# A token mixer's complex factor moved to GpSimd, its sums split in two, and weight pieces converted at other places in an attention kernel on 8 cores

## What was changed

GpSimd makes the complex factor (`coefficients`), ahead of two of its casting loads; the last four casts come after its products. The coarse sines stand ahead of the fine roundings on ScalarE. The sums go by real parts, then imaginary parts, in half chunks of all 128 partitions, copied by ScalarE alone; VectorE's fine cosine product stands behind `gre`. The first keys and values take the high halves of the inputs first. In the attention one part of ScalarE's even step and several weight pieces change place.

```diff
-WO_TAIL = {(-1, "t"): [(0, 0, 0)], (0, "kvB"): [(0, 0, 1)], (0, "t"): [(0, 1, 0), (0, 1, 1)], (0, "s"): [(0, 2, 0), (0, 2, 1)],
-           (0, "v"): [(0, 3, 0)], (1, "qa"): [(0, 3, 1)], (1, "pt"): [(1, 0, 0), (1, 0, 1)]}
+WO_TAIL = {(-1, "t"): [(0, 0, 0)], (0, "kvB"): [(0, 0, 1), (0, 1, 0)], (0, "t"): [(0, 1, 1)], (0, "s"): [(0, 2, 0), (0, 2, 1)], (0, "v"): [(0, 3, 0)], (1, "qa"): [(0, 3, 1)], (1, "pt"): [(1, 0, 0), (1, 0, 1)]}
...
-    pH = lambda q, hh: m.bank[2 * (q % 2) + hh][own(hh)].rearrange("p (j c a) -> p j c a", j=CHUNK, c=SEQS)
+
+    pH = lambda q, i: m.bank[(2 * q + i) % 3][:, 0:HALF // 2].rearrange("p (j c a) -> p j c a", j=PART, c=SEQS)
...
-    fineP = [m.bank[i][:].rearrange("p (j n) -> p j n", j=CHUNK) for i in (1, 2, 4, 5)]
+    fineP = [m.bank[i][:].rearrange("p (j n) -> p j n", j=CHUNK) for i in (7, 1, 2, 0)]
     preP, pimP = (m.bank[i][:].rearrange("p (j n) -> p j n", j=HJ) for i in (4, 5))
     cosP = lambda q: m.bank[6 + q % 2][:].rearrange("p (j n) -> p j n", j=CHUNK)
-    q2P = lambda q: m.bank[6 + q % 2][:].rearrange("p (j c a) -> p j c a", j=CHUNK, c=SEQS)
+    q2P = m.bank[3][:].rearrange("p (j c a) -> p j c a", j=CHUNK, c=SEQS)
 
...
+    def coefficients(pool):
+
+        g = nc.gpsimd
+        count = [0]
+
+        def step(*pairs):
+            for out, x, y, op in pairs:
+                last = g.tensor_tensor(out, x, y, op).then_inc(p_link, 1)
+            count[0] += len(pairs)
+            pool.wait_ge(p_link, count[0])
+
+        ar, ai, w, den, den2, n1, n2, n3, n4, fr, fi = (small[:, i, :] for i in range(11))
+        pool.wait_ge(dec_done, 1)
+        pool.wait_ge(coarse_trig, 1)
+        step((ai, s1[:, :, COARSE], d1[:, :, COARSE], ALU.mult), (ar, c1[:, :, COARSE], d1[:, :, COARSE], ALU.mult))
+        g.tensor_scalar(ar, ar, 1.0, None, ALU.subtract).then_inc(p_link, 1)
+        count[0] += 1
+        pool.wait_ge(den_ready, 1)
+        step((n2, ai, w, ALU.mult), (n3, ai, la, ALU.mult))
+        step((n1, ar, la, ALU.mult), (n4, ar, w, ALU.mult))
+        step((n1, n1, n2, ALU.add), (n3, n3, n4, ALU.subtract))
+        step((fr, n1, den, ALU.mult), (fi, n3, den, ALU.mult))
+        pool.wait_ge(c_in, 16)
+        frb, fib = (t.unsqueeze(2).broadcast_to([P, HJ, SEQS]) for t in (fr, fi))
+        step((prod[:, 0], cs[:, 1], fib, ALU.mult), (cf[:, 0], cs[:, 0], frb, ALU.mult),
+             (prod[:, 1], cs[:, 1], frb, ALU.mult), (cf[:, 1], cs[:, 0], fib, ALU.mult))
+        g.tensor_tensor(cf[:, 0], cf[:, 0], prod[:, 0], ALU.subtract)
+        g.tensor_tensor(cf[:, 1], cf[:, 1], prod[:, 1], ALU.add).then_inc(coeffs, 1)
...
+        def sums(q, i, w, e, first):
+
+            for jj in range(PART):
+                j = q * CHUNK + i * PART + jj
+                for hh in range(HH):
+                    last = nc.tensor.matmul(pH(q, i)[own(hh), jj].rearrange("p c a -> p (c a)"), e[own(hh), j, :],
+                                            w[own(hh), j].rearrange("p c a -> p (c a)"), start=(first and jj == 0), stop=not first,
+                                            skip_group_check=True)
+            return last
+
         for q in range(CHUNKS):
             pe.wait_ge(g_re, q + 1)
+            pe.wait_ge(fine_re, q + 1)
+            for i in range(2):
+                positive(pe, m.h_copied, 2 * q + i - 2)
+                sums(q, i, gre, c2, True)
             pe.wait_ge(g_im, q + 1)
-            pe.wait_ge(fine_re, q + 1)
             pe.wait_ge(fine_im, q + 1)
-            for hh in range(HH):
-                positive(pe, m.h_copied[hh], q - 1)
-            for jj in range(CHUNK):
-                j = q * CHUNK + jj
-                for i, (w, e) in enumerate(((gre, c2), (gim, s2))):
-                    for hh in range(HH):
-                        last = nc.tensor.matmul(pH(q, hh)[:, jj].rearrange("p c a -> p (c a)"), e[own(hh), j, :],
-                                                w[own(hh), j].rearrange("p c a -> p (c a)"), start=(i == 0), stop=(i == 1),
-                                                skip_group_check=True)
-            last.then_inc(h_done, 1)
+            for i in range(2):
+                sums(q, i, gim, s2, False).then_inc(h_done, 1)
...
-        positive(act, g_re, q - 1)
-        positive(act, g_im, q - 1)
+        positive(act, fine_re, q - 1)
         a(cosP(q), c2[:, chunk(q), :], ACT.Sin, bias=m.halfpi[:], scale=-2 * PI).then_inc(fine_trig, 1)
...
-    def copy(act, q, hh):
-        act.wait_ge(h_done, q + 1)
-        dst, src = copied(q, hh)
-        a(dst, src, ACT.Copy).then_inc(m.h_copied[hh], 1)
-
-    def copy_dve(dve, q, hh):
-        dve.wait_ge(h_done, q + 1)
-        if q:
-            dve.wait_ge(m.h_copied[hh], q)
-        dst, src = copied(q, hh)
-        nc.vector.tensor_copy(dst, src).then_inc(m.h_copied[hh], 1)
+    def copy(act, q, i):
+        act.wait_ge(h_done, 2 * q + i + 1)
+        js = slice(q * CHUNK + i * PART, q * CHUNK + (i + 1) * PART)
+        a(m.hT.rearrange("p a (c j) -> p j c a", c=SEQS)[:, js], pH(q, i), ACT.Copy).then_inc(m.h_copied, 1)
...
-        def factor(q):
-
-            v.tensor_tensor(q1, outer(0, q), inner(preP, q), ALU.mult)
+        def cosine(q):
             dve.wait_ge(fine_trig, q + 1)
             dve.wait_ge(dec_done, q + 2)
             v.tensor_tensor(c2[:, chunk(q), :], cosP(q), d2[:, chunk(q), :], ALU.mult).then_inc(fine_re, 1)
-            dve.wait_ge(fine_re, q + 1)
-            after(done(v.tensor_tensor(q2P(q), outer(1, q), inner(pimP, q), ALU.mult)))
-            v.tensor_tensor(gre[:, chunk(q)], q1, q2P(q), ALU.subtract).then_inc(g_re, 1)
+
+        def factor(q):
+
+            positive(dve, g_re, q)
+            v.tensor_tensor(q1, outer(0, q), inner(preP, q), ALU.mult)
+            if q % 2 == 0:
+                positive(dve, g_im, q)
+            after(done(v.tensor_tensor(q2P, outer(1, q), inner(pimP, q), ALU.mult)))
+            v.tensor_tensor(gre[:, chunk(q)], q1, q2P, ALU.subtract).then_inc(g_re, 1)
+            if q:
+                cosine(q)
             if q % 2 == 0:
                 positive(dve, g_im, q - 1)
                 v.tensor_tensor(q3, outer(0, q), inner(pimP, q), ALU.mult).then_inc(q3_ready, 1)
-                dve.wait_ge(g_re, q + 1)
             else:
                 dve.wait_ge(g_re, q + 1)
-                v.tensor_tensor(q2P(q), outer(0, q), inner(pimP, q), ALU.mult).then_inc(q3_ready, 1)
+                v.tensor_tensor(q2P, outer(0, q), inner(pimP, q), ALU.mult).then_inc(q3_ready, 1)
                 dve.wait_ge(q3_ready, q + 1)
                 dve.wait_ge(g_pool, q + 1)
-                v.tensor_tensor(gim[:, chunk(q)], q2P(q), q4, ALU.add).then_inc(g_im, 1)
+                v.tensor_tensor(gim[:, chunk(q)], q2P, q4, ALU.add).then_inc(g_im, 1)
+            if q == 0:
+                cosine(q)
...
+        turn_coarse()
         angle(1)
-        turn_coarse()
...
+        v.reciprocal(den, den).then_inc(den_ready, 1)
         turn(0)
-        turn(1)
         dve.wait_ge(dec_done, 1)
         dve.wait_ge(coarse_trig, 1)
-
-        v.tensor_tensor(ai, s1[:, :, COARSE], d1[:, :, COARSE], ALU.mult)
-        after(done(v.tensor_tensor(ar, c1[:, :, COARSE], d1[:, :, COARSE], ALU.mult)))
-        after(done(v.tensor_scalar(ar, ar, 1.0, None, ALU.subtract)))
-        turn(2)
-        turn(3)
-        dve.wait_ge(fine_turns, CHUNKS)
         v.tensor_tensor(preP, c1[:, :, 0:COARSE], d1[:, :, 0:COARSE], ALU.mult).then_inc(powers_done, 1)
         v.tensor_tensor(pimP, s1[:, :, 0:COARSE], d1[:, :, 0:COARSE], ALU.mult)
-        v.tensor_tensor(n1, ar, la, ALU.mult)
-        v.tensor_tensor(n2, ai, w, ALU.mult)
-        v.tensor_tensor(n3, ai, la, ALU.mult)
-        after(done(v.tensor_tensor(n4, ar, w, ALU.mult)))
-        v.tensor_tensor(n1, n1, n2, ALU.add)
-        after(done(v.tensor_tensor(n3, n3, n4, ALU.subtract)))
+        for q in range(1, CHUNKS):
+            turn(q)
+        dve.wait_ge(fine_turns, CHUNKS)
         dve.wait_ge(coeffs, 1)
-        v.scalar_tensor_tensor(fr, n1, 2.0, den, ALU.mult, ALU.mult)
...
+        def kv_start():
+
+            out, tok, cols = KVP[:, 0, :], slice(0, P), slice(QW, GW)
+            for i in range(PAIRS):
+                pe.wait_ge(m.kv_split, i + 1)
+                pe.wait_ge(m.x_high, TILES * (i // 2 + 1))
+                for c in range(2 * i, 2 * i + 2):
+                    for part in range(2):
+                        mm(out, xh[:, c, tok], m.Wg[0][part][:, c, cols], start=(c == 0 and part == 0), stop=False, skip_group_check=True)
+            for c in range(KC):
+                pe.wait_ge(m.x_split, TILES * (c // PAIRS + 1))
+                last = mm(out, xl[:, c, tok], m.Wg[0][0][:, c, cols], start=False, stop=(c == KC - 1), skip_group_check=True)
+            last.then_inc(kv_done, 1)
+
         def kv_second(g):
             if g == 0:
-                kv(0, 0)
+                kv_start()
...
```

(81 more changed lines are left out.)

## The computation

```python
def tok(A_abslog, A_phase, C, L):                 # C is the input x, L = 1024
    A = jnp.exp(A_abslog + 1j * A_phase)          # 64 x 64 poles
    dtA = jnp.log(A)
    Cc = C[..., 0] + 1j * C[..., 1]
    Cc = Cc * (A - 1.0) / dtA                     # "the complex factor" of the inputs
    t = jnp.arange(L, dtype=jnp.float32)
    K = jnp.exp(dtA[:, :, None] * t)
    return 2.0 * jnp.einsum('chn,hnl->chl', Cc, K).real

def attn(x, Wq, Wk, Wv, Wo):                      # 32 heads of 128, 8 of keys and values
    q, k, v = x @ Wq, x @ Wk, x @ Wv
    o_lin = gla_scan(softmax(q), softmax(k), v, log_sigmoid(k) / 16)
    y = sliding_window_attn(rope(q), rope(k), v)
    return bf16(0.5 * y + 0.5 * o_lin) @ Wo

h = tok(A_abslog, A_phase, x, 1024)
h = h + attn(layernorm(h), Wq, Wk, Wv, Wo)
h = h + ffn(layernorm(h), gate_w, base_w, base_b, lora_A, lora_B)   # top 2 of 8 LoRA experts
```

## The kernel as it stood

| | before |
|---|---|
| time, median of 3 runs | 334.95 us (334.94 to 335.86) |
| the profiled execution | 335.75 us, slowest core's span 333.9 us |
| spans of the eight cores | 326.8 to 333.9 us |
| TensorE busy | 287.3 us (86%) |
| VectorE busy | 259.2 us (78%) |
| ScalarE busy | 215.5 us (65%) |
| GpSimd busy | 48.0 us (14%) |
| TensorE busy from 44 to 66 us | 21.86 us |
| TensorE busy from 66 to 260 us | 181.37 us |
| TensorE busy from 260 to 285 us | 24.11 us |
| casting loads of GpSimd's queue, issue to landing | 18.5 us median of 8 |

### Profiler output for the unedited kernel

One profiled execution on the slowest core, in us unless ns is written; L12 is line 12 of the kernel. 1 busy time (PEld: TensorE's weight loads), 2 busy tenths in 40 slices (PEclk: granted clock), 3 DMA queues, 4 the chain that ended last, 5 costly groups with the idle time before them and its releaser, 6 DMA issues.

```text
span 333.9 us, 5852 instructions; the slowest of 8 cores (326.8 to 333.9 us)
## 1 busy us (share of the span) xinstructions
PE 287.3 (86%) x2030; PEld 171.7 (51%) x2030; DVE 259.2 (78%) x492; ACT 215.5 (65%) x550; POOL 48.0 (14%) x41
## 2 busy tenths in 40 slices
PE   0047499999999899899899899996799899999896
PEld 0047384564765655656556556644444344455452
DVE  6999787988998898899789889785966576549341
ACT  6989545289897797886986985777563655312100
POOL 7476000000005013022031050000000000022000
PEclk9999988999999999999999999999799999999999
DMA  7999929935524926916907800940186997000011
GB/s 99 234 261 185 269 74 236 339 109 157 122 70 134 288 83 160 299 49 171 318 18 208 300 0 0 353 152 3 67 310 188 314 331 301 0 0 2 0 54 74
DMA packets 11405, 52.85 MB, mean 158 GB/s; under 512 B 1648, under 2 KB 2288, under 8 KB 9328
## 3 DMA queue, kind: packets, MB, share of 16 engines
q1 hardware_dynamic: 10080, 49.29, 47.0%
q0 software_dynamic: 1152, 3.15, 6.2%
q10 hardware_dynamic: 144, 0.04, 0.1%
HBM read 54.57 MB, written 1.05 MB: 167 GB/s over the span
## 4 chain that ended last, share of the span: by engine, by line
DVE 36%; PE 24%; issue 18%; ACT 15%; DMA 5%; DVEq 0%; ACTq 0%
PE bank L1051 11%; DVE group L575 9%; ACT work L843 6%; DVE work L940 4%; DMA stage<-in_wo 4%; ACT work L885 3%; DVE work L926 3%; DVE group L639 2%; PE bank L1085 2%; PE bank L1087 2%; PE bank L1086 2%; PE bank L718 2%; ACT group L634 2%; PE bank L720 1%; PE bank L719 1%
## 5 line engine op out<-in xcount | busy, mean ns | idle before, releaser
L718 PE MATMUL bank<-group,x_high 128*128 128x256 f16 (+1 forms) x256 | 84.1, 329 | 0.2
L719 PE MATMUL bank<-group,x_high 128*128 128x256 bf16 (+1 forms) x256 | 84.0, 328 | 0.0
L720 PE MATMUL bank<-group,x_low 128*128 128x256 f16 (+1 forms) x256 | 84.0, 328 | 0.0
L1051 PE MATMUL bank<-group,oT 128*128 128x512 f16 (+1 forms) x256 | 58.4, 387 | 3.8 <-DVE work L926 2.2
L575 DVE TENSOR_TENSOR group<-stage,group 128x1536 bf16<-128x1536 f32 x28 | 48.5, 1752 | 0.0
L1051 PEld LDWEIGHTS bank<-group,oT 128*128 128x128 bf16 x256 | 25.0, 99 | 35.6 <-issue 8.2
L553 ACT ACTIVATE group<-stage 128x1536 f16<-128x1536 f32 x24 | 36.2, 1509 | 0.0
L639 DVE TENSOR_TENSOR group<-stage,group 128x2048 bf16<-128x2048 f32 x12 | 27.4, 2289 | 10.3 <-ACT group L634 10.2
L718 PEld LDWEIGHTS bank<-group,x_high 128*128 128x128 f16 x256 | 25.1, 98 | 19.5 <-issue 7.2
L720 PEld LDWEIGHTS bank<-group,x_low 128*128 128x128 f16 x256 | 25.2, 98 | 16.9 <-issue 1.5
L634 ACT ACTIVATE group<-stage 128x2048 f16<-128x2048 f32 x12 | 23.0, 1915 | 15.9 <-DMA stage<-in_wo 14.0
(11 more groups left out here) (188 smaller groups left out, 528.8 us busy)
## 6 DMA issues: line engine op xcount, KB each, us to landing
stage<-in_wqkv SPq DMA_DIRECT2D x32, 768.0 KB, 10.0
stage<-in_wo SPq DMA_DIRECT2D x12, 1024.0 KB, 7.8
stage<-in_base SPq DMA_DIRECT2D x8, 512.0 KB, 4.9
work<-in_wo SPq DMA_DIRECT2D x4, 1024.0 KB, 13.8
group<-in_wqkv POOLq DMA_DIRECT2D x8, 384.0 KB, 18.5
out_rows<-h_rows SPq DMA_DIRECT2D x4, 256.0 KB, 2.7
stage<-in_ag SPq DMA_DIRECT2D x1, 544.0 KB, 4.2
bias<-in_base_b SPq DMA_DIRECT2D x1, 512.0 KB, 33.5
```

The source lines that it names most:

```text
L718: mm(out, xh[:, c, tok], wv[0], start=(c == 0), stop=False, skip_group_check=True)
L719: mm(out, xh[:, c, tok], wv[1], start=False, stop=False, skip_group_check=True)
L720: last = mm(out, xl[:, c, tok], wv[0], start=False, stop=(c == KC - 1), skip_group_check=True)
L1051: last = nc.tensor.matmul(Y[t][y][:], m.oT[:, t, head, :], w, start=(head == 0 and part == 0), stop=(head == HEADS - 1 and part == 1))
```

## Expected

It took VectorE's chain to bound the token stage and TensorE to be nearly always busy afterwards: 334.95 - 2.5 (token stage) - 1.0 (the tail), with zero for the middle, gave about 331.5 us, range 329.0 to 334.6.

## Measured

Change in run time: -1.6%.

The changed kernel takes 329.86 us (median, 328.98 to 330.98) against 334.95 us before; the ratio is 0.9843, with a 95% interval of 0.9808 to 0.9879. That is 5.1 us less. The profiled execution took 329.51 us.

What follows compares the result with a forecast made beforehand.

Steps and rivals of the forecast that it cites:

- token stage: Before the projections: GpSimd makes the complex factor, fewer sums and a shorter copy follow VectorE's products; 2.5 us less in all.
- the tail: End of the attention: loads of Wo come earlier because VectorE's low halves free their slots sooner; 1.0 us less.
- 24 of TensorE's 25 us from 260 on are busy already: End of the kernel: TensorE has little idle time left there, a reason to take only 1.0 us.
- Piece 1's low half runs a whole step earlier: Last attention steps: this Wo conversion on VectorE moves some 11 us forward, and pieces 3 and 4 follow sooner.
- The 2.3 us of VectorE put into step 14: Late attention step: 2.3 us of added VectorE work, counted against the gain from earlier Wo loads.
- the 3 and 2 us given to them: GpSimd's factor after the coarse sines at 9.6: 3 us of small operations, 2 us on 128 elements each; ready about 15.0.
- the 0.7 to 1.2 us: VectorE's 22 products before the projections: same number, so they end this much earlier once the factor is ready sooner.
- The next step: Behind VectorE's last product: only the imaginary half of the sums and a half-length last copy remain; 1.0 to 1.5 us less.
- The middle: Attention steps: weight pieces move within the steps, mostly hidden by TensorE; zero, give or take 1 us.
- the first projection with the high halves first: Start of the projections: taking high halves of the inputs first starts them about 0.4 us sooner.
- The strongest way to slower: Casting loads of pieces 2 and 3 arrive about 34, delaying VectorE's moments; with crowded attention steps 336.5 us; slower 0.10.

## Review

### Why the prediction was right in time and wrong in where

The forecast was 331.5 us, 3.5 less than before, of which 2.5 in the token stage and 1.0 at the end of the attention. Measured: 5.1 less, with nothing that can be told from zero out of the token stage and all of it from the end.

**The main cause.** The conversions of Wo's 16 pieces stand at other places in the last attention steps. The kernel before with Wo's new places alone took 327.61 us against 333.28 (ratio 0.9824); with only the conversions moved 328.69 (0.9841); the whole change with Wo put back took 333.98 (1.0012). This wins time in two ways.

- The work that TensorE waits for no longer stands behind a conversion. Before, ScalarE converted piece 2 (1.91 us) ahead of the exponentials of q in step 15, and TensorE waited 2.16 us for what hangs on them, on all eight cores; afterwards 0.62. Around this wait the kernel before fell to half clock, 1.2 of 2.4 GHz, for 3.4 to 6.8 us on all eight cores between 228 and 242 us; in the whole change none does. The Trainium skill's page "TensorE: Matmul & The Clock Gate", in its part on the HAM clock gate, has the engine drop to 1.2 GHz when it has been idle; the trace agrees, with products of 512 columns 0.427 us apart instead of 0.216 on core 0 of the kernel before.
- The loads come earlier. Those of pieces 3 to 8 go into slots that VectorE's low half of the piece three ahead must free; the low halves of pieces 1, 3 and 4 moved forward by 9.9, 5.7 and 6.1 us, the loads followed, and the low half of the last piece came 6.0 us earlier. TensorE's waits for pieces of Wo fell from 1.5 us to 0.2 (mean of eight cores).

With the conversions at their new places and the loads from piece 4 on held back, so that piece 4 landed 1.5 us later than before, the kernel took 336.74 us against 335.4: the new order alone, with late loads, gains nothing. The same run kept the 0.62 us wait, 1.5 us won between steps 13 and 15, and the full clock on seven of eight cores until 245 us: the loads are not the whole of it. From step 13 to the last product with Wo the change won 5.9 us on the mean: 3.0 us less idle time of TensorE, and 3.2 us less lost to a lower clock (0.3 of these 3.2 only in that one execution of the kernel before; the two sum to a little more than the whole). How the gain divides between order and loads no run isolates: where the loads are late, the time won by the order is waited away.

**The step that failed: the size of the tail.** The prediction took 1.0 us for it, by the earlier loads alone, since "24 of TensorE's 25 us from 260 on are busy already". It looked behind the place where the time was lost, and it had no term for the order of work or for the clock. In the 48 us ahead of 258 TensorE idled 6.6 us on the slowest core before, and 3.6 after. The row of clock digits in the profile of the kernel before showed the fall (a 7 at 234 us) before anything was run. Measured, the tail was worth 5.9 us.

**"Piece 1's low half runs a whole step earlier": true, but not the cause by itself.** It moved by 9.9 us, for the 11 estimated. Moving piece 1 alone gave 334.16 against 335.4 us (ratio 0.995), a third of what all conversions give. The 2.3 us of VectorE put into step 14 cost nothing that can be seen: steps 13 to 15 became 1.5 us shorter with all conversions moved, and stayed at 20.7 us with piece 1 moved alone. Which other conversions bring these 1.5 was not isolated; the 1.54 us that TensorE waits less behind piece 2's conversion is the largest item in the trace.

**The token stage: the products were right, the sums were not.** VectorE was to start its products at 15.0 by having GpSimd compute the factor. It started at 16.20 on the slowest core, as before (16.25). The coarse sines were ready at 9.6 as estimated, but GpSimd's small operations took longer than the 3 and 2 us given to them (which by themselves make 14.6, not 15.0): 6.3 us, of which 5.4 for the last fourteen. The timeline of the kernel after, core 4:

```profile
10.69 4.47 POOL L214 TENSOR_TENSOR work<-work 128x32 f32<-128x32 f32 x12
...
15.65 0.46 POOL L234 TENSOR_TENSOR work<-work 128x128 f32<-128x128 f32 x1
...
16.20 0.69 DVE L362 TENSOR_TENSOR base_parts<-work,bank 128x512 f32<-128x512 f32 x1 [2.06 <-POOL work L234]
```

VectorE still ended its products 1.35 us earlier on the mean of eight cores, because the new order of the 22 products runs in 14.0 us instead of 15.3: it is idle for 0.2 us instead of 0.9 between them, and more of them start before the one ahead has ended. That is luck in part: the 0.7 to 1.2 us were forecast from an earlier start. The next step, that only half of the last sums and of the last copy remain behind them and win another 1.0 to 1.5, is the one that failed: the last 39 matmuls of the sums wait for a 16 KB packet of their own instructions, which comes late while the weight loads fill the DMA engines. It began at 30.82 on the mean, the sums resumed 2.3 us later, and the projections started at 44.96 instead of 44.50. With the loads of later pieces held until the sums were copied, the packet came at 26.91, matmuls followed each other within 0.01 us there on every core, the projections started at 41.86, and the kernel took 325.17 against 333.28 us (ratio 0.9744). So about the forecast 2.5 us could be had, behind a wait that neither the chain nor a semaphore named. In the kernel before the wait was smaller: 0.66 us from one matmul to the next at that place, mean of eight cores. VectorE ended so late that it hid most of it.

**The middle: right.** Pieces of the projection weights at other places were counted as zero; from the inputs to step 13 the kernel took 168.3 instead of 168.6 us. Part of that is the first projection with the high halves first, expected to bring 0.4 us; no run isolated it.

**The strongest way to slower: half right, and harmless.** The casting loads of pieces 2 and 3 were forecast to arrive at about 34 us, ahead of the moments in VectorE's program. On the slowest core they landed at 29.9 and 35.0, and VectorE waited 2.92 us for the second:

```profile
35.09 0.69 DVE L591 TENSOR_TENSOR group<-stage,group 128x512 bf16<-128x512 f32 x1 [2.92 <-DMA group<-in_wqkv]
```

The rows that the moments need came only at 38.95, so nothing was lost.

**The sum.** 331.5 was 1.6 above the result, inside the range, because an expected 2.5 that did not come was outweighed by a tail of 5.9 taken for 1.0. The time was right by luck, the account was not.

### What to carry to other kernels

Where staging slots are recycled, a conversion does two things: it holds up whatever stands behind it on its engine, and it frees a slot. Put it behind the work that TensorE waits for, and follow the slots through the later loads; here one piece moved alone brought 0.5%, the whole series 1.6%. Look for TensorE's idle time and its clock in the stretch ahead of the place where it runs without a break; what it does there afterwards is fixed work. An "issue" pause at a fixed instruction count of a long unrolled program, in a stretch where the DMA share is near 1, is worth checking against the instruction packets: here delaying loads that nobody needed yet brought 1.0%, and shortening the arithmetic nothing.

### What the runs showed of the hardware

- Instructions come by DMA, and a packet of them can be late while data fill the DMA engines. 16 KB packets of queue 8 appear through the whole trace, 17 in all; the first one on TensorE's path began at 29.3 to 31.9 us with the DMA share at 1.0, and at 26.3 to 28.5 with 1.5 MB of loads held. The Trainium skill's page "Runtime: NRT & Kernel Launch", under "Instruction fetch mechanics", says that instructions are refilled in 16 KiB blocks by a DMA queue of the sequencer's own, and calls the cost mostly hidden. The size agrees; the cost does not here: 0.62 to 2.80 us from one matmul to the next at that place on the eight cores after the change.
- From the start of that packet to the first matmul behind it took 2.29 to 2.38 us on every core after the change, though the packet itself is recorded with 0.9 to 1.3 us. What fills the rest is not in the trace. That this queue feeds TensorE is inferred from the fixed distance and from the run with the loads held; the trace does not name the engine.
- In the profiled execution of the kernel before, the granted clock was 0.81 and products of 512 columns went 0.263 us apart instead of 0.216, for stretches of 7.5 to 15 us near 55 us on all cores, and the clock fell to 0.81 again for 4.3 and 4.7 us after 261 us on the slowest core and one other. None of the seven other profiles showed it, not even that with the Wo part put back, so it belongs to that execution and not to the change: from the inputs to step 13 the two kernels are 0.3 us apart all the same.
- With the conversions moved and the loads of Wo from piece 4 on held, ScalarE waited 6.2 to 6.3 us for piece 4 on four cores and 8.1 to 8.8 us on the four others, TensorE then idled 3.1 to 3.2 and 4.3 to 5.6 us, and only the second four fell to half clock, for 6.8 us: a difference of some 2.4 us in a transfer became 3.4 to 4.5 us from step 15 to the last product with Wo.
- In the kernel before, half clock began on each core between 0.3 us before and 2.7 us after the end of a wait of 2.16 us in the last steps, and lasted 3.4 or 6.8 us. With that wait at 1.55 us six of eight cores fell, for 3.4 us each; of the five kernels with it at 0.62 us one had two cores fall there, one had one, and three had none.
